# Small attentions: the value products of two units of four heads in one visit, with four buffers for the turned maps

**Profile.** The page is one execution under the profiler, slowest core; times in us unless marked ns, Lnnn a source line. Parts: engine busy times, 40 slices in busy tenths (PEclk is TensorE's granted clock), DMA queues, the critical chain, the costliest instruction groups (busy, mean ns, idle before and its releaser), DMA issues.

```text
span 2581.4 us, 51032 instructions
## 1 busy us (share of the span) xinstructions
PE 2305.0 (89%) x19714; PEld 1607.8 (62%) x19714; DVE 1752.9 (68%) x5562; ACT 1283.2 (50%) x3714; POOL 141.2 (5%) x180
## 2 busy tenths in 40 slices
PE   7899889898899989999889988999889998899898
PEld 3667556675566755677556765557655576555765
DVE  6775777647777577774777757776477665776656
ACT  3365444653446544474444744447344473444734
POOL 0000100001000010000100000000010000000010
PEclk7999999989999999998999999999999999999999
DMA  4034000430004300042000420005200051000510
GB/s 158 1 84 99 17 5 1 101 81 17 5 1 102 81 17 5 1 112 71 17 5 1 118 64 19 3 1 131 51 19 3 1 136 46 19 3 9 140 34 5
DMA packets 312434, 115.15 MB, mean 45 GB/s; under 512 B 268753, under 2 KB 295377, under 8 KB 311937
## 3 DMA queue, kind: packets, MB, share of 16 engines
q1 hardware_dynamic: 312192, 111.90, 17.1%
HBM read 63.64 MB, written 48.23 MB: 43 GB/s over the span
## 4 chain that ended last, share of the span: by engine, by line
PE 51%; DVE 26%; DMA 8%; ACT 7%; issue 4%; POOL 3%; SPq 1%; DVEq 0%; ACTq 0%
PE banks L409 6%; PE banks L344 5%; PE banks L465 5%; ACT PP L823 3%; DVE nm L1163 3%; PE banks L549 3%; PE banks L341 2%; PE banks L576 2%; PE banks L293 2%; PE banks L504 2%; POOL mv L1697 2%; PE banks L682 2%; DVE xn L1075 2%; PE banks L433 2%; DMA pv_d<-PP 1%
## 5 line engine op out<-in xcount | busy, mean ns | idle before, releaser
L823 ACT ACTIVATE PP<-banks,nm 128x128 f32<-128x128 f32 x1568 | 446.4, 398 | 242.6 <-DVE nm L1163 137.4
L1163 DVE TENSOR_REDUCE nm<-banks 128x4 f32<-128x512 f32 (+1 forms) x400 | 261.0, 674 | 194.8 <-PE banks L344 126.0
L409 PE MATMUL banks<-w_sb,PP 128*128 128x128 f32 x1536 | 250.3, 287 | 57.7 <-ACT PP L823 27.9
L409 PEld LDWEIGHTS banks<-w_sb,PP 128*128 128x128 f32 x1536 | 167.8, 143 | 145.9 <-issue 59.9
L293 PE MATMUL banks<-identb 128*128 128x256 bf16 x1408 | 236.8, 282 | 20.2 <-ACT PP L978 17.8
L1697 POOL TENSOR_TENSOR mv<-mv,half 128x2 f32<-128x2 f32 x160 | 112.9, 706 | 2271.2 <-DVE mv L1060 2271.2
L1206 DVE COPY PP<-banks 128x512 f32<-128x512 f32 x256 | 175.5, 689 | 69.5 <-PE banks L409 65.8
L465 PE MATMUL banks<-w_sb,qk 128*128 128x128 f32 x1280 | 194.6, 289 | 1.3 <-DVE qk L1307 1.3
L465 PEld LDWEIGHTS banks<-w_sb,qk 128*128 128x128 f32 x1280 | 159.7, 191 | 33.4 <-issue 14.5
L814 ACT ACTIVATE xnT<-banks 128x256 f32<-128x256 f32 x128 | 49.2, 385 | 256.0 <-PE banks L301 256.0
L293 PEld LDWEIGHTS banks<-identb 128*128 128x128 bf16 x1408 | 134.4, 102 | 61.0 <-ACT PP L978 24.5
(11 more groups left out here) (281 smaller groups left out, 4364.6 us busy)
## 6 DMA issues: line engine op xcount, KB each, us to landing
va<-v_d SPq DMA_DIRECT2D x32, 512.0 KB, 5.1
o_d<-oa SPq DMA_DIRECT2D x64, 256.0 KB, 3.8
va<-o_d SPq DMA_DIRECT2D x32, 512.0 KB, 4.3
pv_d<-PP SPq DMA_DIRECT2D x32, 256.0 KB, 3.5
oa<-pv_d SPq DMA_DIRECT2D x32, 256.0 KB, 3.1
v_d<-PP SPq DMA_DIRECT2D x16, 512.0 KB, 3.9
v_d<-tmp SPq DMA_DIRECT2D x16, 512.0 KB, 5.7
w_sb<-weights SPq DMA_DIRECT2D x1, 5603.0 KB, 24.2
```

The lines of the kernel that those rows point to most:

```text
L409: e = pe.transpose(bank(k, 2)[:, cols(j)], P[k][:, 512 * (u % 2) + 128 * j:][:, 0:128], ident)
L823: e = act.activation(P[k][:, 512 * (u % 2) + 128 * j:][:, 0:128], bank_[:, cols(j)], ACT.Exp, bias=nm[k][:, m:m + 1])
L1163: e = dve.tensor_reduce(m, b3(scores[:, 0:maps * 128], maps), AX.X, ALU.max, negate=True)
```

**Old kernel.**

| what | before |
|---|---|
| median of 3 runs | 2590.73 us |
| span of the profiled execution | 2581.4 us |
| TensorE (PE), matmul | 2305.0 us busy, 89% |
| TensorE (PEld), weight load | 1607.8 us, 62% |
| VectorE (DVE) | 1752.9 us, 68% |
| ScalarE (ACT) | 1283.2 us, 50% |
| GpSimd (POOL) | 141.2 us, 5% |

**Task.**

```python
qh, kh, vh = (split_heads(q, w_q), split_heads(k, w_k), split_heads(v, w_v))   # B, 16, 128, 8
score = jnp.einsum('bhqd,bhkd->bhqk', qh, kh) / jnp.sqrt(jnp.float32(D_K))
score = jnp.where(mask[:, None, :, :] == 0, -jnp.inf, score)
attn = jax.nn.softmax(score, axis=-1)
out = jnp.einsum('bhqk,bhkd->bhqd', attn, vh)
out = out.transpose(0, 2, 1, 3).reshape(B, S, HEADS * D_K)
return jnp.einsum('bse,ed->bsd', out, w_o) + b_o
```

**Patch.** An even unit's visit does no value product any more; the visit of the odd unit waits for its own turned map and then does both units. The turned maps get four places, two in the second half of `PP` and two in `tmp`, which the first mixture uses as scratch. VectorE's copy of a turned map waits for the value product four units back and not two. The load of `pick_ld` at the start goes to another tile, `mixd`, since `tmp` is now in use in the first attention. The number of chunks, their order, the times of `weave` and the calls of `spare` stay.

```diff
         P, PT = [p[:, 0:1024] for p in PP], [p[:, 1024:2048] for p in PP]
+        PT4 = [[PT[k][:, 0:512], PT[k][:, 512:1024], tmp[k][:, 0:512], tmp[k][:, 512:1024]] for k in range(LANES)]
-        pick_ld = tmp[0][0:3 * E3, 0:E3 // 2 * 128]
+        pick_ld = mixd[1][0:3 * E3, 0:E3 // 2 * 128]
@@ def values(u) of pe_small_attention
                 if g < 3:
                     spare(pe, k, 3, 1)
+                if g % 2 == 0:
+                    return
                 pe.wait_ge(pT_ok[k], pT_ok.n(i, 8 * s + u))
-                for j in range(HQ):
-                    e = pe.matmul(bank(k, 3)[32 * j:32 * j + 32, cols(g)], v4[:, b, HQ * g + j, :],
-                                  PT[k][:, 512 * (u % 2) + 128 * j:][:, 0:128], start=True, stop=True,
-                                  tile_position=(0, 32 * j))
-                e.then_inc(o_ps[k], 1)
+                for n in (u - 1, u):
+                    for j in range(HQ):
+                        e = pe.matmul(bank(k, 3)[32 * j:32 * j + 32, cols(n % 4)], v4[:, b, HQ * (n % 4) + j, :],
+                                      PT4[k][n % 4][:, cols(j)], start=True, stop=True, tile_position=(0, 32 * j))
+                    e.then_inc(o_ps[k], 1)
@@ dve_small_attention
-                        if n >= 2:
-                            dve.wait_ge(o_ps[k], o_ps.n(i, 8 * s + n - 2))
-                        dve.tensor_copy(PT[k][:, cols(n % 2, 512)], bank(k, 2)).then_inc(pT_ok[k], 1)
+                        if n >= 4:
+                            dve.wait_ge(o_ps[k], o_ps.n(i, 8 * s + n - 4))
+                        dve.tensor_copy(PT4[k][n % 4], bank(k, 2)).then_inc(pT_ok[k], 1)
```

**Forecast.** TensorE was taken to bound the kernel where the change acts: 19 us off its stream, 3 to 5 us back at the ends, a few more lost in other waits, so 11 us less, from 2590.7 to 2580 us, between 2560 and 2600.

**Effect.** New time over old: 1.0059, so slower.

The changed kernel took 2599.65 us (median of 7 runs, 2594.5 to 2611.59), the kernel before, in 7 runs beside it, 2586.75 us (2581.0 to 2594.73). The ratio is 1.0059, 95% interval 1.004 to 1.0079: slower by 0.6%, 13 us on the medians. The profiled execution of the changed kernel has a span of 2607.7 us, near the upper end of its runs.

A forecast was written before the change was run, and what follows sets the result against it.

The forecast's parts named there:

- A visit costs more than its work, and merging two saves 0.10 to 0.20 us: TensorE's value-product visits: entering and leaving one costs 0.10 to 0.20 us; 128 fewer take 13 to 26 us off its stream.
- TensorE bounds the kernel there, so the stream's saving is mostly saved time: Where the change acts: TensorE, 89% busy with 51% of the wait chain, so a visit's cost is mostly paid in the span.
- the 19 us off the stream: TensorE's instruction stream: the forecast's saving from 128 fewer visits, within 13 to 26 us.
- The waits hardly change: Value products behind the turns: no waiting for their copies, before or after, except at each attention's end; no size given.
- 3 to 5 us, at most 10, given back at the ends of the attentions: ScalarE's copy of bank 3 waits 0.2 to 0.36 us longer in 32 attentions of a lane; 3 to 5 us back.
- The strongest way to the other side, delay of turns and scores by the moved product: Following turn and scores delayed 0.2 us in each of 128 pairs, nothing saved: 2610 us; chance of slower 0.19.

The follow-up runs named there:

- the second trace: Changed kernel run once more, unaltered, for a second trace and more runs, against the kernel before: 2603.59 us, ratio 1.0066.

**Why the prediction was wrong.**

The forecast was 11 us less, 2580 us; measured were 13 us more, 2599.65 us. The main cause of the measured outcome: the value products of the even units had filled time in which TensorE has to wait for the exponential anyway. Taking them out of there freed almost nothing and made the waits longer (0.89 to 1.25 us at one place that recurs), and with these emptied visits TensorE's granted clock fell to 1.2 GHz within the small attentions. Of 15 such attentions none was below full clock before, and 4 and 7 in two traces of the changed kernel, which made nearly each of them about 3 us longer. With a single spare matmul put into each emptied visit none was, and the kernel took 1.0013 of the time of before, against 1.0059 and 1.0066 without. The intervals of the kernels with and without spares (0.9995 to 1.0031, 1.004 to 1.0079) do not touch. So about 0.5% of the time (12 us) goes with the clock, and the delays at full clock add up to some 4 us. That the emptied visits bring the lower clock is shown by these runs; what about them brings it is not (see the end of this section).

Point by point:

- **A visit costs more than its work, and merging two saves 0.10 to 0.20 us: held.** An emptied visit brings TensorE 0.36 to 0.45 us forward, a doubled one costs 0.22 us more than a single one (0.58 against 0.36 us), so a pair saves 0.14 to 0.23 us of instruction stream. Over 128 pairs that is 18 to 29 us of TensorE's stream, against the 13 to 26 us that were forecast.
- **TensorE bounds the kernel there, so the stream's saving is mostly saved time: failed.** This is the step that decided the sign: the 19 us off the stream were counted as time, and nothing of them became time. A busy share of 89% over the kernel, and 52.6 us of 57.9 in such an attention, did not say that TensorE's stream sets its length. With the even products left out altogether, and 2.6 us of TensorE's work gone from each first-layer attention, it became only 0.2 us shorter. What bounds it is the chain of scores, maximum, exponential and turned map: the next turn started 3.29 us behind the scores with and without a value product between them. The wait of 0.89 us behind ScalarE at that spot stood in the trace of before and could have been read.
- **The waits hardly change: failed.** The forecast looked only at whether the value products themselves wait, which they hardly do (2.2 us ahead of them over the whole kernel before). What stands behind them does: idle time ahead of the turned maps rose from 57.7 to 68.7 us, and to 72.1 us in the second trace.
- **3 to 5 us, at most 10, given back at the ends of the attentions: not contradicted.** ScalarE's wait for bank 3 went from 30.0 to 35.0 us, in 24 waits as before. How much of these 5 us of ScalarE's idle time is time of the kernel was not measured.
- **The strongest way to the other side, delay of turns and scores by the moved product, was named, but as a loss of 0.2 us in each of 128 pairs.** That sum was given as 2610 us; 128 x 0.2 us on 2590.7 us makes 2616 us. The delay is real and smaller: an attention is 0.20 or 0.33 us longer at full clock, 4 us in all. With the emptied visits kept and the products of the odd ones doubled, the delay was 0.84 us for each attention and the ratio 1.0045.
- **The clock was in no term of the sum.** It is the larger part of the loss. The mean granted clock of the runs was 0.980 before, 0.974 and 0.972 in the changed kernel, 0.972 with the even products left out, and 0.982 with one or three spares in the emptied visits. The page of the kernel before already had rows on it: its granted clock is at 8 tenths in two slices besides the first one, which the text ahead of the prediction passes over.

The Trainium skill, "TensorE: Matmul & The Clock Gate", section "What's actually happening", says that the throttled state is the default and that activity releases it. The comparison of the changed kernel with and without the spares agrees: one more small matmul in each emptied visit, 51.83 against 51.07 us busy in a first-layer attention, and all 15 stretches stayed at 2.4 GHz.

What stays open: how busy TensorE is over an attention does not by itself say where the clock falls. With the even products left out, a first-layer attention has only 49.99 us of work in 57.73 us, and the clock fell in one of seven; in the changed kernel, with 51.07 us, it fell in three and in four of seven. The wait does not say it either: it is 1.24 us in one such attention of the kernel without the even products, which stays at full clock, and 1.18 us with one spare. Then, outside the small attentions the changed kernel's traces are also longer: from the first to the last of the 15 stretches, 1409 and 1406 us lie between them, against 1400 us before. The single traces of the other kernels give 1399 to 1409 us, and the 1409 us belong to the kernel with one spare, which is hardly slower than before. I can't assign these microseconds. Nor was it tried to put the merged products where they delay neither turn nor scores.

**What to carry to other kernels.**

Before work is taken out of, or moved within, the busiest engine's stream, look at the next wait behind it in the timeline: if that wait ends with another engine's result, the work may be free there and its removal only lengthen the wait, as here, where the turn behind it started 3.29 us after the scores in both kernels. On TensorE such a filler can be worth keeping or even adding, since taking it out can cost a second time, by the clock (12 us here, which one spare matmul in each emptied visit won back); compare the granted clock of the same stretch over several turns, not only the mean. From the third turn on, the length of one stretch at full clock repeated from turn to turn and from trace to trace to 0.04 us here. So it shows a change's own effect apart from the clock's, which the times of whole runs, 14 to 17 us apart for one kernel, can't.

**What the runs showed of the hardware.**

I had not expected the granted clock to fall where TensorE never stands idle for long: in a first-layer attention of the changed kernel the longest wait ahead of the fall was 1.25 us, and the same wait one turn earlier passed without a fall. With the same instructions the falls came, but for two, at different places in the two traces of the changed kernel (11 of 30 stretches in all), and one small matmul of about 0.11 us in each emptied visit was enough for none in 15. And the kernel without the even products, with 30 us less for TensorE to do, was 0.6% slower than the kernel before the change.
